# 4-bit weight decoding moved from the attention steps into the feed-forward pairs

### Which function is being tuned?

```python
x = x + attention(layernorm(x))      # x (2, 1024, 512); 32 query heads, 8 key heads, HD 128, window 64
x = x + ffn(layernorm(x))

def dequant_nf4(q, absmax, shape):   # q: int32 codes 0..15, one absmax for every 64
    w = NF4_CODE[q.reshape(-1)]
    w = w.reshape(-1, 64) * absmax[:, None]
    return w.reshape(shape)

def ffn(x):                          # M = 1792
    Wg, Wu = dequant_nf4(gate_q, ...), dequant_nf4(up_q, ...)      # (M, 512)
    Wd = dequant_nf4(down_q, ...)                                  # (512, M)
    g = einsum('bsh,mh->bsm', x, Wg)
    u = einsum('bsh,mh->bsm', x, Wu)
    return einsum('bsm,hm->bsh', silu(g) * u, Wd)
```

### What does the change do?

Only the two tiles of the first feed-forward pair are still decoded in attention, in iterations 13 and 14 (before: 14 tiles in iterations 0 to 13), and stored in HBM and loaded from there once.

The weights of each later pair are decoded while the pair before it is computed, in six pieces of 128 by 512 (gate, up and down of two tiles), without a trip through HBM. Now ScalarE makes the lines (ten activations a piece), VectorE the minima and maxima (six operations a piece, in two halves), and GpSimd the sum and the product with absmax. VectorE's work on each half is placed after the hidden products and, for the last five halves, between the residual additions of the down products.

The down products rotate over four PSUM banks (`ps_o` and `ps_r`) instead of two. GpSimd's rounding of the hidden activations gets a second operation (multiply by 1.0, add 0.0).

```diff
-NF_ITS = MT
+NF_FIRST = 13
+NF_ITS = NF_FIRST + 2
+HALVES = 12
...
-        w_ffn = nc.dram_tensor("w_ffn_dram", (MT, P, 3 * D), F32).ap()
+        w_ffn = nc.dram_tensor("w_ffn_dram", (2, P, 3 * D), F32).ap()
...
+            code_q = sb(ffn, "code_q", [P, 2, STEP], I32)
+            code_am = sb(ffn, "code_am", [P, 2, STEP])
+            line = sb(ffn, "line", [P, 8, STEP])
+            part = sb(ffn, "part", [P, 2, STEP])
+            level = sb(ffn, "level", [P, STEP])
...
+        ps_down = ps_o + ps_r
...
+            for n in range(2):
+                iteration(None, NF_FIRST + n, NF_FIRST + n - N_KV, NF_FIRST + n + 1 - N_KV, n)
+            nf_store(1, NF_CHUNKS - 1)
+            iteration(None, ITS - 1, N_KV - 1, None)
...
-            for i in range(PAIRS):
-                if i:
-                    sp.wait_ge(sem("gateup_split"), i * 4)
-                    sp.wait_ge(sem("down_split"), i * 2)
-                sp.dma_start(wf_raw, w_ffn[2 * i:2 * i + 2].rearrange(
-                    "t p (m d) -> p t m d", m=3)).then_inc(sem("wf_loaded"), 16)
+            sp.dma_start(wf_raw, w_ffn.rearrange("t p (m d) -> p t m d", m=3)).then_inc(sem("wf_loaded"), 16)
+            def code_load(i, p, k):
+                kind, t = k // 2, k % 2
+                pair = slice(p + 1, p + 2) if i is None else bass.ds(i + (p + 1), 1)
+                cols = slice(kind * D, kind * D + D)
+                if p or k >= 2:
+                    sp.wait_ge(sem("pos_lines_done"), of_pair(i, p, 6, k - 1))
+                    sp.wait_ge(sem("weight_made"), of_pair(i, p, 6, k - 1))
+                else:
+                    sp.wait_ge(sem("out_added"), 4 * STEPS)
+                loaded = sem(f"code_loaded{k % 2}")
+                sp.dma_start(code_q[:, k % 2, :], codes.rearrange("(q t) p c -> q t p c", t=2)[pair, t, :, cols]
+                             .rearrange("o p c -> (o p) c")).then_inc(loaded, 16)
+                for half in range(2):
+                    sp.dma_start(code_am[64 * half:64 * half + 64, k % 2, :],
+                                 absmax.rearrange("(q t) h c -> q t h c", t=2)[pair, t, half, cols]
+                                 .broadcast_to([64, D])).then_inc(loaded, 16)
+            for k in range(6):
+                code_load(None, 0, k)
+            with sp.Fori(0, PAIRS - 2) as i:
+                for k in range(6):
+                    code_load(i, 1, k)
...
+            def round_h(i, p, n):
+                tb, t = n // 2, n % 2
+                pool.wait_ge(sem("h_ready"), of_pair(i, p, 8, n + 1))
                 waits_end()
-                for a, (t, m) in enumerate((t, m) for t in range(2) for m in kinds):
-                    raw = wf_raw[:, t, m, :]
-                    pool.tensor_scalar(wf_hi[:, t, m, :], raw, 1.0, 0.0, ALU.mult, ALU.add
-                                       ).then_inc(sem(name + "_rounded"), 1)
-                    pool.wait_ge(sem(name + "_rounded"), (off * n + a + 1) if i is None else i * n + (off * n + a + 1))
-                    pool.tensor_tensor(wf_lo[:, t, m, :], raw, wf_hi[:, t, m, :].bitcast(F32),
-                                       ALU.subtract).then_inc(sem(name + "_split"), 1)
-            def wf_down(i, off):
-                split_wf(i, off, (2,), "down")
-            def round_h(i, off):
+                pool.tensor_scalar(hT_hi[:, t, STEP * tb:STEP * tb + STEP], h_full[:, t, :],
+                                   1.0, 0.0, ALU.mult, ALU.add).then_inc(sem("h_rounded"), 1)
+            def make_weight(i, p, k):
+                if p or k:
+                    pool.wait_ge(sem("weight_made"), of_pair(i, p, 6, k))
+                pool.wait_ge(sem("neg_least"), of_pair(i, p, 6, k + 1))
+                pool.wait_ge(sem("pos_most"), of_pair(i, p, 6, k + 1))
+                pool.tensor_tensor(level[:], part[:, 0, :], part[:, 1, :], ALU.add
+                                   ).then_inc(sem("level_made"), 1)
+                pool.wait_ge(sem("level_made"), of_pair(i, p, 6, k + 1))
+                pool.tensor_tensor(wf_raw[:, k % 2, k // 2, :], level[:], code_am[:, k % 2, :], ALU.mult
+                                   ).then_inc(sem("weight_made"), 1)
+            def ffn_pair(i, p, more=True):
                 for n in range(8):
-                    tb, t = n // 2, n % 2
-                    pool.wait_ge(sem("h_ready"), (8 * off + n + 1) if i is None else i * 8 + (8 * off + n + 1))
-                    waits_end()
-                    pool.tensor_scalar(hT_hi[:, t, STEP * tb:STEP * tb + STEP], h_full[:, t, :],
-                                       1.0, None, ALU.mult).then_inc(sem("h_rounded"), 1)
+                    round_h(i, p, n)
+                    if more and n in (3, 5, 7):
+                        make_weight(i, p, (n - 3) // 2)
+                if not more:
+                    return
+                pool.wait_ge(sem("up_ready"), of_pair(i, p, 8, 8))
+                pool.wait_ge(sem("weight_made"), of_pair(i, p, 6, 3))
+                waits_end()
+                for a in range(3):
+                    split_gateup(i, p + 1, a)
+                make_weight(i, p, 3)
+                pool.wait_ge(sem("weight_made"), of_pair(i, p, 6, 4))
+                waits_end()
+                split_gateup(i, p + 1, 3)
+                make_weight(i, p, 4)
+                make_weight(i, p, 5)
+                pool.wait_ge(sem("weight_made"), of_pair(i, p, 6, 6))
+                pool.wait_ge(sem("down_ready"), of_pair(i, p, TILES, TILES))
+                waits_end()
+                for a in range(2):
+                    split_down(i, p + 1, a)
             pool.wait_ge(sem("wf_loaded"), 16)
-            split_wf(None, 0, (0, 1), "gateup")
-            wf_down(None, 0)
-            with pool.Fori(0, PAIRS - 1) as i:
-                round_h(i, 0)
-                pool.wait_ge(sem("wf_loaded"), i * 16 + 32)
-                pool.wait_ge(sem("up_ready"), i * 8 + 8)
-                split_wf(i, 1, (0, 1), "gateup")
-                pool.wait_ge(sem("down_ready"), i * TILES + TILES)
-                wf_down(i, 1)
-            round_h(None, PAIRS - 1)
+            for a in range(4):
+                split_gateup(None, 0, a)
+            for a in range(2):
+                split_down(None, 0, a)
+            ffn_pair(None, 0)
+            with pool.Fori(0, PAIRS - 2) as i:
+                ffn_pair(i, 1)
+            ffn_pair(None, PAIRS - 1, more=False)
...
+            def code_line(j, of):
+                _, slope, intercept = NF_LINES[j]
+                return act.activation(line[:, j, :], of, ACT.Copy, bias=intercept, scale=slope)
+            def code_lines(i, p, h):
+                k = h // 2
+                q = code_q[:, k % 2, :]
+                at, name, least, js = ((3, "neg", "neg_least", (1, 2, 3)), (7, "pos", "pos_most", (4, 5, 6, 7)))[h % 2]
+                if h % 2 == 0:
+                    act.wait_ge(sem(f"code_loaded{k % 2}"), of_pair(i, p, 144, 48 * (k // 2 + 1)))
+                if p or k:
+                    act.wait_ge(sem(least), of_pair(i, p, 6, k))
+                act.activation(line[:, at, :], q, ACT.Copy, bias=(-7.0, -8.0)[h % 2]
+                               ).then_inc(sem(name + "_shifted"), 1)
+                if h % 2 == 0:
+                    code_line(0, q)
+                act.wait_ge(sem(name + "_shifted"), of_pair(i, p, 6, k + 1))
+                for j in js:
+                    last = code_line(j, line[:, at, :])
+                last.then_inc(sem(name + "_lines_done"), 1)
...
-            with act.Fori(0, PAIRS - 1) as i:
+                code_lines(None, 0, 2 * tb + 1)
+            for h in range(8, HALVES):
+                code_lines(None, 0, h)
+            with act.Fori(0, PAIRS - 2) as i:
                 for n in range(8):
                     silu(i, 1, n)
+                    code_lines(i, 1, n)
+                for h in range(8, HALVES):
+                    code_lines(i, 1, h)
+            for n in range(8):
+                silu(None, PAIRS - 1, n)
...
+            step(None, 2 * NF_FIRST, n=0)
+            step(None, 2 * NF_FIRST + 1, n=0)
             dve.wait_ge(sem("out_added"), 4 * STEPS // 2)
-            step(None, 2 * NF_ITS, False, extra={"start": variances_of(0, 4, TILES)})
-            step(None, 2 * NF_ITS + 1, False, extra={"start": variances_of(4, 8, TILES)})
-            step(None, STEPS - 2, False)
+            step(None, STEPS - 4, n=1, extra={"start": variances_of(0, 4, TILES)})
+            step(None, STEPS - 3, n=1, extra={"start": variances_of(4, 8, TILES)})
...
-            def down(i, p, t0, t1):
-                for t in range(t0, t1):
-                    dve.wait_ge(sem("down_ready"), of_pair(i, p, TILES, t + 1))
-                    r = resid[:, t, :]
-                    dve.tensor_tensor(r, ps_o[t % 2][:], r, ALU.add).then_inc(sem("down_added"), 1)
+            def down(i, p, t):
+                dve.wait_ge(sem("down_ready"), of_pair(i, p, TILES, t + 1))
```

(189 more changed lines are left out.)

29 lines of the change are left out of this document (13 added, 16 removed).

### Where does the old version spend its time?

How to read it: one execution, slowest core, us unless ns; L and a number is a source line. 1 busy time by engine, 2 the same in 40 slices (tenths; PEclk the granted TensorE clock), 3 DMA queues, 4 the chain that set the end, 5 groups by cost and what they waited for, 6 DMA issues and landing times.

```text
span 1782.7 us, 26807 instructions
## 1 busy us (share of the span) xinstructions
PE 1689.3 (95%) x8452; PEld 1421.4 (80%) x8452; DVE 1065.1 (60%) x1959; ACT 545.3 (31%) x1624; POOL 979.2 (55%) x1442
## 2 busy tenths in 40 slices
PE   8798999899899979898999989899999999999999
PEld 7677878787787868687877878788888888888887
DVE  6767777677777676776667766744564233233233
ACT  3333433333343434333334433334431100100100
POOL 6667576666667673767566676623333343343341
PEclk8899999999999999999999999999999999999999
DMA  5212221322212221213222222211110010010002
GB/s 186 81 63 73 71 82 52 104 80 75 72 63 74 68 96 31 91 53 104 75 81 72 64 69 71 84 52 41 47 36 1 36 36 0 35 35 0 35 0 94
DMA packets 57999, 110.72 MB, mean 62 GB/s; under 512 B 7392, under 2 KB 41696, under 8 KB 53856
## 3 DMA queue, kind: packets, MB, share of 16 engines
q1 hardware_dynamic: 48736, 94.40, 15.7%
q10 hardware_dynamic: 9216, 15.73, 3.5%
HBM read 79.17 MB, written 15.20 MB: 53 GB/s over the span
## 4 chain that ended last, share of the span: by engine, by line
PE 62%; DVE 12%; POOL 10%; DMA 7%; issue 6%; SPq 2%; ACT 1%; POOLq 0%; DVEq 0%; ACTq 0%
PE ps_r L934 27%; PE ps_o L934 11%; PE ps_p L934 9%; PE ps_s L934 9%; DMA w_raw<-w_qkv_dram 5%; PE ps_s L1033 4%; POOL qkv_lo L321 3%; PE ps_p L1051 2%; POOL probs L370 2%; DMA nf_am<-absmax_dram 2%; POOL qkv_hi L317 2%; POOL nf_line L355 2%; DVE nf_line L672 2%; DVE nf_line L680 1%; DVE nf_line L671 1%
## 5 line engine op out<-in xcount | busy, mean ns | idle before, releaser
L934 PE MATMUL ps_r<-xnT_hi,qkv_hi 128*128 128x512 f32 x768 | 305.5, 398 | 2.7 <-DVE xnT_lo L644 1.4
L934 PE MATMUL ps_r<-xnT_lo,qkv_hi 128*128 128x512 f32 x768 | 301.5, 393 | 0.0
L934 PE MATMUL ps_r<-xnT_hi,qkv_lo 128*128 128x512 f32 x768 | 300.8, 392 | 0.0
L370 POOL TENSOR_TENSOR probs<-probs,rsum 128x512 f32<-128x512 f32 x128 | 135.2, 1058 | 254.9 <-DVE rsum L727 254.8
L523 ACT ACTIVATE probs<-masked_s,negmax 128x128 f32<-128x128 f32 x512 | 198.9, 391 | 201.0 <-DVE negmax L719 200.9
L934 PE MATMUL ps_r<-wo_hi,oT_hi 128*128 128x512 f32 x512 | 215.1, 420 | 0.2 <-DVE resid L792 0.2
L426 POOL TENSOR_SCALAR hT_hi<-h_full 128x512 fp32r<-128x512 f32 x56 | 95.2, 1699 | 215.2 <-DVE h_full L876 215.2
L1033 PE MATMUL ps_s<-kT,qT 128*128 128x128 f32 x1024 | 150.3, 304 | 59.8 <-DVE masked_s L711 55.0
L934 PE MATMUL ps_r<-wo_lo,oT_hi 128*128 128x512 f32 x512 | 204.6, 400 | 0.0
L934 PE MATMUL ps_r<-wo_hi,oT_lo 128*128 128x512 f32 x512 | 203.7, 398 | 0.0
L1033 PEld LDWEIGHTS ps_s<-kT,qT 128*128 128x128 f32 x1024 | 142.8, 213 | 72.7 <-DVE masked_s L711 63.7
(11 more groups left out here) (96 smaller groups left out, 3722.0 us busy)
## 6 DMA issues: line engine op xcount, KB each, us to landing
w_raw<-w_qkv_dram SPq DMA_DIRECT2D x15, 1536.0 KB, 8.9
w_raw<-w_o_dram SPq DMA_DIRECT2D x16, 1024.0 KB, 4.9
vshift<-vtile ACTq DMA_DIRECT2D x48, 256.0 KB, 3.8
nf_q<-codes_dram SPq DMA_DIRECT2D x84, 128.0 KB, 2.3
nf_am<-absmax_dram SPq DMA_DIRECT2D x168, 64.0 KB, 2.8
w_ffn_dram<-nf_line SPq DMA_DIRECT2D x84, 128.0 KB, 1.7
w_raw<-w_ffn_dram SPq DMA_DIRECT2D x7, 1536.0 KB, 6.2
out_dram<-resid SPq DMA_DIRECT2D x16, 256.0 KB, 2.0
```

Of the source, the lines that this page charges most:

```text
L370: pool.tensor_tensor(p, p, rsum[:, j, :, None].broadcast_to([P, 4, P]), ALU.mult).then_inc(sem("normalised"), 1)
L934: last = pe.matmul(ps, s, m, start=(a == 0), stop=(a == n - 1))
```

### How long did it take before?

| | |
|---|---|
| time, median of 3 | 1781.41 us (1778.08 to 1784.95) |
| span of the profiled execution | 1782.7 us |
| busy, share of the span: PE | 1689.3 us, 95% |
| DVE | 1065.1 us, 60% |
| POOL | 979.2 us, 55% |
| ACT | 545.3 us, 31% |
| DMA traffic | 110.72 MB, mean 62 GB/s |

### What did the forecast say?

During decoding the chip was taken to wait on VectorE, while feed-forward TensorE was 99% busy. From 1781 us, 75 us gained in attention and 25 us lost in the pairs gave 1731 us, range 1705 to 1762.

### What happened to the run time?

Run time stayed within half a per cent, up by 0.39%.

The kernel after takes 1787.2 us (median of 12 runs, 1781.9 to 1789.3) against 1779.4 us before: ratio 1.0039, 95% interval 1.0028 to 1.0051. It is slower by 0.4%, where 1731 us was forecast. The profiled execution of after spans 1787.5 us.

The account below looks back on a forecast made before the run.

Parts of the forecast that it names:

- The gain in attention: In attention, taking twelve of fourteen decoded tiles out could return 90 us; 75 us was counted.
- The mechanism: In attention, 36.8 of TensorE's 48 idle us are the score product waiting for VectorE's masking, which stands behind decoding.
- The cut from 90 to 75 us: In attention, some waits will reappear behind ScalarE or a weight load, so 75 us is counted instead of 90.
- VectorE's amount: In each feed-forward pair, VectorE gets 36 more operations of 512 columns, 26 to 40 us beside some 22 now.
- The loss in the pairs: In the feed-forward part, 2 to 5 us lost in each of five or six pairs, 6 in the first; 25 us.
- work against work: In feed-forward pairs, 18 to 24 us of VectorE work against 14 us of TensorE tiles; four banks hide about 4.
- the lost clock: In attention, granted clock 0.97: 3% of 702 busy us, with 48 idle about 69 us per 750 us.
- The way to the other side: In six feed-forward pairs, VectorE's operations exceed 1.1 us, hidden products fall behind, 14 us lost each; about 1790 us; slower 0.05.

Follow-up runs that it names:

- the loads apart: Kernel after, but a piece's codes wait only for ScalarE's lines two pieces before, not GpSimd's product; GpSimd waits for absmax itself: 1755.7 us.

### Why was the forecast wrong?

**The main cause.** Taking the decoding out of attention gained what it promised and more: with attention changed and nothing decoded in the feed-forward pairs the kernel took 1687.9 us, 91.5 us less than before. Decoding in the pairs then cost 99.3 us, 16.6 us a pair, because every engine runs in program order and decoding stands there in front of the instructions that free TensorE's banks: ScalarE's silus behind lines that wait for a load, VectorE's additions behind minima and maxima, those behind GpSimd's sum. The net is the 8 us by which the kernel became slower.

**The gain in attention (forecast 75 us, measured 91.5).** The mechanism was right: TensorE's 36.8 us of waiting for the masking between 250 and 1000 us went to nothing, and the granted clock rose from 0.97 to 1.00. The cut from 90 to 75 us, for waits that would reappear behind other engines, was not needed: the wait for the probabilities stayed at 7.4 us (7.9 before) and no new one came.

**VectorE's amount (forecast 26 to 40 us more a pair, measured 38).** Right, near its upper end. A two-input operation of VectorE on data in SBUF takes 0.68 us alone and up to 1.78 us beside a two-input operation of GpSimd; with the loads apart and GpSimd's sum and product cut to 8 columns, the minimum of two lines fell from 1.56 to 0.87 us and the time from 1755.7 to 1722.8 us. The Trainium skill, "SBUF — State Buffer", section "SBUF: two separate sides", says that such a VectorE instruction and a GpSimd instruction that reads SBUF take a shared port pair by turns, the second standing until the first is done. The trace agrees, with a minimum that began at 1416.06 us, while GpSimd's sum ran from 1415.57 to 1417.29 us, and ended at 1417.84 us, 1.78 us long.

**The loss in the pairs (forecast 25 us in all, 2 to 5 us a pair; measured 99.3 us, 16.6 a pair).** This is the step that failed. It was worked out as work against work: 18 to 24 us of VectorE instructions beside 14 us of TensorE tiles, less 4 us hidden by four banks. Three things were missing in it, and GpSimd's sum besides.

- *The ring of waits.* Codes and absmax had two buffers, freed by GpSimd's product, which follows GpSimd's rounding of the hidden activations, which follows the hidden product, which follows the silu, which stands behind the lines that wait for the load. One turn took 12.7 to 12.8 us (GpSimd's sums began at 1415.57, 1428.27 and 1441.07 us), while TensorE's gate and up products for the same stretch take 10.9 us (two silus 5.44 us apart). So the eighth silu was 5.8 us late, and TensorE stood for 4.65 us before its fifth down tile. With codes loaded as soon as ScalarE had read the buffer, nothing left out, the sums came 10.88 us apart and the kernel took 1755.7 us, 31.5 us less. With VectorE's decoding cut to 8 columns and the ring left, the sums were still 12.1 to 12.3 us apart (1405.02, 1417.16 and 1429.45 us), and it took 1749.0 us.
- *The start of the down product.* VectorE's work there was as large as forecast: from its first addition to the last decoding operation of the pair it took 23.6 us (1444.91 to 1468.51). But it began 9.5 us after TensorE's first down tile (1435.39), with the late silu and 4.4 us of decoding in front of it. TensorE's four banks, 5.4 us of work, were used up by then, so they hid nothing of the lag that followed: in this pair the gate and up products took 43.5 us, with no loss, and the sixteen down tiles 38.2 us (1435.39 to 1473.57) instead of 21.8, at the rate of 0.227 us a matmul.
- *The clock.* After such a stall TensorE ran at 1.2 GHz for a while: 0.50 of 2.4 GHz from 1445.2 to 1448.6 us, after 4.3 us of standing still. From 1300 to 1640 us the granted clock was 0.94, and 0.98 with the loads apart. The forecast charged the lost clock to attention and not to the stalls that it foresaw in the pairs. From 1300 to 1700 us TensorE stood idle 50 of 400 us, and its 1421 matmuls took 349.6 us; at the rate of the kernel that decodes nothing there (1502 in 340 us) they would take an estimated 322 us. By this estimate about 28 of the 78 us lost in that stretch are matmuls that ran slowly, and 50 are standing still.

GpSimd's sum is what is left when the load and VectorE's work are out of the way: with the loads apart and VectorE's decoding on 8 of 512 columns, an addition stood 3.81 us behind a wait for it, and the kernel took 1706.0 us; with the sum and product narrow too it took 1692.3 us. Its sum and product were worth 33 us when cut before VectorE's work and 14 us when cut after it, since they also lengthen VectorE's operations. The Trainium skill, "PSUM — Partial Sum Buffer", section "Engine vs sequencer instructions", calls the queues of ScalarE, VectorE and GpSimd strict FIFO. The trace agrees, with a silu that began 5.8 us late behind lines that waited for a load.

**The way to the other side (forecast about 1790 us, 14 us a pair).** This other outcome, given a chance of 0.05, came close to the measured 1787.2 us and 16.6 us a pair, and had the hidden products late. Its cause was VectorE's operations taking over 1.1 us, and only three of the six did (1.13, 1.32 and 1.14 us on average). The hidden products were late through ScalarE's wait for the load: with VectorE's decoding on 8 columns they still waited up to 6.0 us for a silu. So its number was near in part by luck.

### What carries over to other kernels?

Work moved into a stage where TensorE has no slack is priced by where it stands in each engine's order, not by whether its busy time fits: list what waits in front of the instruction that frees a bank. Follow each double buffer round its ring of engines and compare one turn with the time that TensorE gives it; here the ring took 12.7 us against 10.9 us, and freeing the codes at their last reader, not at the end of the ring, brought 31.5 us with the same work. A stall of a few microseconds should be charged with the slow clock behind it; here that was, by estimate, 28 us beside 50 us of standing still.

### What was not expected of the hardware?

- GpSimd's rounding of 128x512 fell from 1.70 us on average (multiply alone) to 0.83 us with a second operation that adds zero, though VectorE had more to do beside it. In the kernel before, GpSimd's rounding of the weights, of the same size and with the second operation, took 0.62 us on average.
- VectorE's additions that read one operand from PSUM kept to 0.68 us on average while GpSimd's two-input operations ran; VectorE's operations with both inputs in SBUF went from 0.68 to as much as 1.78 us, and GpSimd's two-input operations from 1.29 to as much as 1.81 us.
- GpSimd's one-input rounding, too, lengthens a VectorE operation that starts beside it with both inputs in SBUF: 1.10 us against 0.68.
